# Exponent shifts fetched two half-units earlier in three transfers, stacking in pieces, and weighing in one run

## The edit

`AHEAD` becomes 8. The negated, turned maxima are written by four small VectorE instructions, each to 32 columns of a tile of 8 partitions by 128, where one instruction wrote 128 partitions by 32; with this the rows of a block take 3 transfers where they took 16. The rows of a block are issued in the even units. `stack` is cut into five pieces, four of 6 transfers and one for the values, given out in five successive units. In TensorE's order the two weighings of a unit, with their sums, both stand in the second half of the next unit; before, the first stood there, and the second in the first half of the unit after that.

```diff
--- before.py
+++ after.py
@@ -580,7 +580,7 @@
     BLOCKS = IU // 2
     QUERIES = NPIX // 4
     WAVES = 2 * IU
-    AHEAD = 6
+    AHEAD = 8
     FILLS = 2 * HG
     NST = 2
     TILES = NPIX // P
@@ -590,8 +590,9 @@
     NQKV = 6 * GROUPS
     FIRST = 6
     STACKED = 16 * (6 * HG + 1)
-    ROWS = 16 * 4 * (P // ROW)
-    TURN = 3
+    ROWS = 16 * 3
+    TURN = 2 + P // ROW
+    PIECES = 4
 
     ctx = ExitStack()
     with ctx:
@@ -620,7 +621,7 @@
         mxp = [N.sb(f"mxp{e}", [P, 2, HG, HALVES]) for e in range(2)]
         top = N.sb("top", [P, ROW])
         top_turned = N.sb("top_turned", [P, ROW])
-        shift = N.sb("shift", [P, ROW], F16)
+        shift = N.sb("shift", [2 * HG, P], F16)
 
         ex = [[[N.sb(f"ex{p}{e}{s}", [P, BANK]) for s in range(HG)] for e in range(2)]
               for p in range(2)]
@@ -730,35 +731,35 @@
                 wait(sp, stored, 16 * b)
                 sp.dma_start(xr[:, :, :], image_tile(x_in, b)).then_inc(r_loaded, 16)
 
-            def stack(m, g):
+            def stack(m, g, piece):
                 e = g % 2
-                if in_prologue(m):
-                    sp.wait_ge(lo_staged, 4 * g + 4)
+                units_before = IU * (m - 1) + IU // GROUPS * (g + 1)
+                if piece == PIECES:
+                    wait_both(sp, (v_staged, 6 * m + 2 * g + 2), (pv_ready, 2 * units_before))
+                    sp.dma_start(v[g][:, :, :], vstaged[:, :, :]).then_inc(stacked[g], 16)
+                    return
+                part = piece // 2
+                if piece == 0:
+                    wait_both(sp, (exp_ready, FILLS * units_before), (lo_staged, 12 * m + 4 * g + 2))
                 else:
-                    wait_both(sp, (lo_staged, 12 * m + 4 * g + 4), (v_staged, 6 * m + 2 * g + 2))
-
-                wait(sp, pv_ready, 2 * (IU * (m - 1) + IU // GROUPS * (g + 1)))
-                for h in range(HG):
+                    sp.wait_ge(lo_staged, 12 * m + 4 * g + 2 * part + 2)
+                dst, parts = ((qst, (0, 1, 0)), (kst, (0, 0, 1)))[part]
+                for h in range(piece % 2 * HG // 2, (piece % 2 + 1) * HG // 2):
                     low, high = [r for r in range(4) if r != h and r != (0 if h == HG - 1 else HG - 1)]
-                    for dst, part, parts in ((qst, 0, (0, 1, 0)), (kst, 1, (0, 0, 1))):
-                        for r, s in zip((h, low, high), parts):
-                            sp.dma_start(dst[g][r * HEAD:(r + 1) * HEAD, h, :],
-                                         staged[e][part][s][h * HEAD:(h + 1) * HEAD, :]
-                                         ).then_inc(stacked[g], 16)
-                if in_prologue(m):
-                    sp.wait_ge(v_staged, 2 * g + 2)
-                sp.dma_start(v[g][:, :, :], vstaged[:, :, :]).then_inc(stacked[g], 16)
+                    for r, s in zip((h, low, high), parts):
+                        sp.dma_start(dst[g][r * HEAD:(r + 1) * HEAD, h, :],
+                                     staged[e][part][s][h * HEAD:(h + 1) * HEAD, :]
+                                     ).then_inc(stacked[g], 16)
 
             def load_rows(b, x):
                 sp.wait_ge(turned, TURN * (BLOCKS * b + x + 1))
                 g, q0 = x // 4, x % 4 * QUERIES
-                for a in range(P // ROW):
-                    for w in range(2):
-                        for h0, h1, at in ((0, HG - 1, HG - 1), (HG - 1, HG, 0)):
-                            q = q0 + w * P + a * ROW
-                            sp.dma_start(qst[g][at * HEAD:at * HEAD + 1, h0:h1, q:q + ROW],
-                                         shift[a * ROW + w * HG + h0:a * ROW + w * HG + h1, :]
-                                         ).then_inc(row_loaded[x % 2], 16)
+                for w in range(2):
+                    q = q0 + w * P
+                    sp.dma_start(qst[g][3 * HEAD:3 * HEAD + 1, 0:HG - 1, q:q + P],
+                                 shift[w * HG:w * HG + HG - 1, :]).then_inc(row_loaded[x % 2], 16)
+                sp.dma_start(qst[g][0:1, HG - 1, q0:q0 + QUERIES], shift[HG - 1:2 * HG:HG, :]
+                             ).then_inc(row_loaded[x % 2], 16)
 
             def prologue():
                 load_x(0)
@@ -766,24 +767,27 @@
                     sp.dma_start(stage_w[n].rearrange("p (k n) -> p k n", k=KC),
                                  w.rearrange("(k p) n -> p k n", p=P)).then_inc(w_loaded[n], 16)
                 sp.dma_start(bo[:, :], b_o).then_inc(c_loaded, 16)
-                stack(0, 0)
-                stack(0, 1)
+                for piece in range(PIECES + 1):
+                    stack(0, 0, piece)
+                for piece in range(PIECES + 1):
+                    stack(0, 1, piece)
                 sp.wait_ge(w_low, 4)
                 load_r(0)
                 load_x(1)
                 sp.wait_ge(rows_set, 4 * GROUPS)
                 load_rows(0, 0)
-                stack(0, 2)
+                for piece in range(PIECES + 1):
+                    stack(0, 2, piece)
 
             def unit(b, u, qkv=True):
-                if u == 2 and not in_prologue(b):
-                    stack(b, 2)
-                if u % 2 and has_wave(b, 2 * u - 1):
-                    load_rows(*((b, (u + 1) // 2) if u < IU - 1 else (b + 1, 0)))
-                if u == 12 and qkv:
-                    stack(b + 1, 0)
-                if u == 18 and qkv:
-                    stack(b + 1, 1)
+                if u <= PIECES and not in_prologue(b):
+                    stack(b, 2, u)
+                if 8 <= u <= 8 + PIECES and qkv:
+                    stack(b + 1, 0, u - 8)
+                if 16 <= u <= 16 + PIECES and qkv:
+                    stack(b + 1, 1, u - 16)
+                if u % 2 == 0 and has_wave(b, 2 * u - 1):
+                    load_rows(*((b, u // 2 + 1) if u < IU - 2 else (b + 1, 0)))
 
             def epilogue(b):
                 sp.wait_ge(o_added, 6 * (b + 1))
@@ -995,13 +999,13 @@
                     else:
                         scores(b, u, e, 2)
                     scores(b, u, e, 3)
-                    if lagging(b, u, 2 - e):
-                        weigh(*before(b, u, 2 - e), 1 - e)
+                    if e == 1 and lagging(b, u, 1):
+                        weigh(*before(b, u, 1), 0)
+                        weigh(*before(b, u, 1), 1)
                     if has_wave(b, 2 * u + e):
                         wave(b, 2 * u + e)
 
             def epilogue(b):
-                weigh(b, IU - 2, 1)
                 weigh(b, IU - 1, 0)
                 weigh(b, IU - 1, 1)
                 for i in range(6):
@@ -1073,8 +1077,10 @@
                     shifted = BLOCKS // 2 * b + (x - 1) // 2
                     if not (isinstance(b, int) and b == 0 and x == 0):
                         dve.wait_ge(row_loaded[(x - 1) % 2], ROWS * (shifted + 1))
-                    nc.vector.tensor_scalar(shift[:, :], top_turned[:, :], -1.0, None, ALU.mult
-                                            ).then_inc(turned, 1)
+                    for a in range(P // ROW):
+                        nc.vector.tensor_scalar(shift[:, a * ROW:(a + 1) * ROW],
+                                                top_turned[a * ROW:a * ROW + 2 * HG, :], -1.0, None, ALU.mult
+                                                ).then_inc(turned, 1)
 
             def invert_sum(b, x, step):
                 at = INVERSE * (BLOCKS * b + x)
```

## The program it belongs to

```python
x = x + _L0_conv_ref(_gn(x), ...)                 # stage 1
t = _to_tokens(x)                                  # 1024 tokens of 384
t = t + _L1_attn_ref(_ln_t(t), Wq, Wk, Wv, Wo, bo) # stage 2
t = t + _L1_ffn_ref(_ln_t(t), ...)                 # stage 3

def _L1_attn_ref(x, Wq, Wk, Wv, Wo, bo):           # H = 12 heads, HD = 32
    q = (x @ Wq.T).reshape(b, n, H, HD).transpose(0, 2, 1, 3)   # k and v alike
    scores = jnp.einsum('bhqd,bhkd->bhqk', q, k) * SCALE
    probs = jax.nn.softmax(scores, axis=-1)
    out = jnp.einsum('bhqk,bhkd->bhqd', probs, v)
    return out.transpose(0, 2, 1, 3).reshape(b, n, c) @ Wo.T + bo
```

## The kernel as it stood

| what | value |
|---|---|
| time, median of 3 runs | 3753.39 us (3748.05 to 3753.74) |
| the profiled execution's own time | 3763.35 us |
| its span | 3761.4 us |
| PE (TensorE) busy | 2824.3 us, 75% |
| DVE (VectorE) busy | 1778.2 us, 47% |
| ACT (ScalarE) busy | 1586.8 us, 42% |
| POOL (GpSimd) busy | 1369.0 us, 36% |
| maximum over a wave (DVE, line 1062) | 384 times, 2286 ns each |
| exponential of a tile (ACT, line 1226) | 1536 times, 596 ns each |
| sum of a pair of tiles (POOL, line 1350) | 768 times, 1294 ns each |

### Its profile

One profiled execution on the slowest core, in us unless ns is written; L12 is line 12 of the kernel. 1 busy time (PEld: TensorE's weight loads), 2 busy tenths in 40 slices (PEclk: granted clock), 3 DMA queues, 4 the chain that ended last, 5 costly groups with the idle time before them and its releaser, 6 DMA issues. The chain is left out here.

```text
span 3761.4 us, 65040 instructions
## 1 busy us (share of the span) xinstructions
PE 2824.3 (75%) x23600; PEld 1366.2 (36%) x23600; DVE 1778.2 (47%) x2072; ACT 1586.8 (42%) x2582; POOL 1369.0 (36%) x1096
## 2 busy tenths in 40 slices
PE   5997566776776767667667666767666599999999
PEld 4553223333332433333333333334222244444444
DVE  6763454545546445445545545544443233333332
ACT  3231244454444435435445444444433344444443
POOL 2231244544444445445445445544444211110110
PEclk9898768888888888888888888888887799999999
DMA  3331301001101002000110110100100211111000
GB/s 120 114 125 70 121 23 41 24 24 55 43 12 64 24 24 75 23 24 24 65 34 24 52 28 19 57 24 24 57 1 1 84 34 34 34 33 31 22 30 34
DMA packets 96285, 164.49 MB, mean 44 GB/s; under 512 B 41217, under 2 KB 45118, under 8 KB 94974
## 3 DMA queue, kind: packets, MB, share of 16 engines
q1 hardware_dynamic: 95998, 160.66, 13.7%
HBM read 59.13 MB, written 37.75 MB: 26 GB/s over the span
## 5 line engine op out<-in xcount | busy, mean ns | idle before, releaser
L1350 POOL TENSOR_TENSOR b_pair<-b_ex 128x512 f32<-128x512 f32 x768 | 973.7, 1294 | 1247.6 <-ACT b_ex L1226 1246.2
L1062 DVE TENSOR_REDUCE b_mxp<-b_mx 128x4 f32<-128x2048 f32 x384 | 877.7, 2286 | 1128.1 <-PE b_mx L915 1128.1
L1226 ACT ACTIVATE b_ex<-b_st 128x512 f32<-128x512 f32 x1536 | 867.1, 596 | 1252.3 <-PE b_st L899 1239.9
L899 PE MATMUL b_st<-b_qst,b_kst 97*128 97x256 f16 (+1 forms) x3072 | 616.5, 311 | 739.2 <-DMA b_qst<-b_shift 650.9
L899 PEld LDWEIGHTS b_st<-b_qst,b_kst 97*128 97x128 f16 (+1 forms) x3072 | 260.4, 106 | 1106.9 <-issue 639.9
L932 PE MATMUL b_pv<-b_ex,b_v 128*32 128x256 f32 x6144 | 451.4, 415 | 0.0
L1516 PE MATMUL c_hid<-c_z,c_wi 128*128 128x512 f16 x1728 | 406.2, 381 | 11.3 <-DVE c_z L1588 11.3
L1531 PE MATMUL c_acc<-c_gs,c_wo 128*128 128x512 f16 x1728 | 404.0, 379 | 0.0
L1595 DVE TENSOR_TENSOR c_gs<-c_g,c_gs 128x512 f16<-128x512 f32 x192 | 132.8, 692 | 482.2 <-ACT c_gs L1668 482.2
L1664 ACT ACTIVATE c_g<-c_hid,c_bias 128x512 f32<-128x512 f32 x192 | 131.4, 684 | 363.2 <-PE c_hid L1516 363.1
L940 PE MATMUL b_pv<-b_pair,b_ones 128*32 128x256 f32 x3072 | 252.3, 403 | 0.8 <-POOL b_pair L1350 0.8
(11 more groups left out here) (162 smaller groups left out, 2630.0 us busy)
## 6 DMA issues: line engine op xcount, KB each, us to landing
a_x<-in_x SPq DMA_DIRECT2D x8, 1536.0 KB, 6.4
a_ob<-a_x SPq DMA_DIRECT2D x8, 1536.0 KB, 7.1
after_conv<-a_ob SPq DMA_DIRECT2D x24, 512.0 KB, 2.6
b_xl<-after_conv SPq DMA_DIRECT2D x8, 1536.0 KB, 6.9
b_qst<-b_staged0q SPq DMA_DIRECT2D x192, 64.0 KB, 2.0
b_kst<-b_staged0k SPq DMA_DIRECT2D x192, 64.0 KB, 2.0
b_v<-b_vstaged SPq DMA_DIRECT2D x24, 512.0 KB, 3.6
b_xr<-after_conv SPq DMA_DIRECT2D x8, 1536.0 KB, 6.9
```

The costliest lines, as they stand in the source:

```text
L899: last = nc.tensor.matmul(st[n % NST][:, j * QUERIES:(j + 1) * QUERIES], kst[g][0:depth, s, kt * P:(kt + 1) * P], qst[g][0:depth, s, q0:q0 ...
L1062: nc.vector.reduce_max(mxp[x % 2][:, w // 2, :, w % 2], mx[:, :, :], AX_X).then_inc(mx_taken, 1)
L1226: nc.scalar.activation(ex[u % 2][e][s][:, :], st[n % NST][:, :], ACT.Exp, scale=SCALE).then_inc(exp_ready, 1)
L1350: nc.gpsimd.tensor_tensor(pair[u % 2][s][:, :], ex[u % 2][0][s][:, :], ex[u % 2][1][s][:, :], ALU.add).then_inc(pair_ready, 1)
```

## A guess before measuring

The prediction took TensorE's wait for the rows of shifts, 6.9 us per block, plus slow clock behind it, as the bound; at 16.5 us per block, 96 x 9.1 = 874 us less gives 2,880 us, 8 times in 10 between 2,790 and 2,975.

## On the chip

The edit saved 18.7% of the run time.

The changed kernel takes 3052.34 us, the median of 4 runs (3049.25 to 3057.63), beside 3753.56 us before in the same comparison: a ratio of 0.813, with a 95% interval of 0.8109 to 0.8152. It is 701 us faster. The forecast was 2,880 us, so 172 us of the expected gain did not come.

What follows compares the result with a forecast made beforehand.

Steps and rivals of the forecast that it cites:

- the wait for the rows of shifts: Attention stage, head of every block: TensorE's 6.9 us wait, 650.9 us over 95 blocks, should vanish with three transfers and more lead.
- the idle cost clock as well: After each wait, first scores to wave take 5.37 us against 3.96 per later half; 1.4 us more back per block.
- a block in the middle of an image: Attention stage: a block of about 25.6 us falls to 16.5 us; 15.9 if all four halves ran at 3.96 us.
- a little waiting of the waves: First halves of about 2.4 us barely exceed a 2.29 us maximum, so waves wait a little, most where VectorE normalises.
- the step that took TensorE for the limit everywhere: Attention stage: VectorE needs 12.9 us per block of 25.6, ScalarE 11.4, GpSimd 12.0, so TensorE stays the limit.
- the uneven halves: Weighing in one run saves a few TensorE switches but leaves first halves short, about 2.4 us.
- The way to the other side: Every wave waits for a whole maximum: 9.2 us per block against 8.3 gained, ending at 3,840 us; slower given 0.02.

## Review

### Why the prediction was right about the cause, and 172 us too low

**Right: the wait for the rows of shifts was the limit, and it vanished.** TensorE had waited 651 us for them over 95 blocks; in the changed kernel's trace nobody waits for them. The main cause of the 701 us is the cut from sixteen transfers a block, at 0.675 us each on one queue, to three: the three transfers alone, in the kernel before, took it from 3754.8 to 3073.2 us, 682 us less. The lead of eight halves alone, with sixteen transfers, reached 3211.1 us, 544 us less: each of the two removes most of the wait by itself, but with the lead alone TensorE still waited 208 us for the rows, nearly all of it behind the stacking on the same queue. The lead and the pieces of stacking together add 71 us to the three transfers: with the old places of the weighing kept, all the rest of the change took 3001.8 us.

The Trainium skill, in "DMA: Bandwidth & Descriptors", section "Issuing engines are not separate DMA queues", says that the time a sequencer takes to initiate a transfer is usually small relative to the transfer. Here it was not small: the rows were of 0.1 to 0.2 KB, each issue took 0.675 us, and sixteen came to 10.8 us a block. With the three transfers alone, the issue of a last row took 0.59 us of the 1.67 us from its start to the scores that waited for it (1508.04 to 1509.71).

**Right: the idle cost clock as well.** The low clock held for 811 us of the attention stage before and holds for 167 us after, by the granted clocks recorded between the first and the last scores. The mean granted clock of the stage rose from 0.83 to 0.95.

**Right: a block in the middle of an image.** It was forecast at 16.5 us, from four halves of 3.96 us and a little waiting of the waves. Units 7 to 21 take 8.14 us on average, 16.3 a block, and 7.92, 15.8 a block, with the weighings back in their old places, so that the little waiting came from the run of weighings as forecast.

**Wrong: the step that took TensorE for the limit everywhere, from busy shares over a long window, and priced all blocks at 16.5 us.** The prediction named the place, saying that waves would wait most where VectorE normalises the next image, but gave it no term of its own in the sum. VectorE's 12.9, ScalarE's 11.4 and GpSimd's 12.0 us per block were means over whole images. But most of their normalising work for the next image is bunched in the first seven of the 24 units. These take 79.5 us an image (mean of seven images) where 57.7 was forecast at 8.25 a unit: 152 us in seven images. The stage as a whole takes 1736 us where 96 x 16.5 = 1584 was forecast, also 152 us more, so the heads of the images are, in sum, its whole error: the other units and the last image come out even. The remaining 20 us are mostly in the stage's length before, put at 96 x 25.6 = 2458 us where it took 2441.

**Why the profile before did not show the heads.** The wait for the rows lay over them. Before, units 0 to 6 took 13.0 us each and units 7 to 21 took 12.8, hardly a difference; after, 11.4 and 8.1. The run without the square root shows it outright: it gives back 36.7 us in the changed kernel (3015.7 us) and nothing in the kernel before (3749.6 beside 3747.2 us), where the wait for the rows grew from 651 to 670 us in its place. A unit in which ScalarE had nearly 5 us more to do (1.48 of squares, 0.69 of root, twice 1.28 of tables) cost nothing as long as the rows were later still.

**What the heads consist of.** They stand 157 us over units of 8.14 in seven images. The loads of tables around the root are 37 us of time, the squares and the upper halves of the normalised values another 20 (2995.5 us with both cut down). In five images TensorE has a gap of 2.1 to 2.8 us where the loop over the images returns, 12.5 us in all, and in unit 0 ScalarE waits 20.4 us in all behind the four small writings of the shifts (last section). The other parts, by the traces, are VectorE's and GpSimd's work for the normalisation (GpSimd is busy 9.8 of the 9.9 us of unit 1 with ScalarE cut down) and the matmuls at the low clock behind each wait. How the rest divides among all these was not tried and stays open.

The Trainium skill, in "ScalarE: Activation LUTs", section "What ACT_TABLE_LOAD costs", gives 1283 ns for a load, and 2.66 us for a switch with the drain that it counts to it. The load agrees: 1283 ns, in all 14 that precede the root. The drain is not to be seen in this trace: a load that starts at 1365.12 is followed by the root at 1366.42. By the Trainium skill's 2.66 us, 28 switches would make 74 us (an estimate). Leaving them out measured 37 us.

**Half right: the uneven halves.** The prediction said that weighing in one run leaves first halves of about 2.4 us, hardly more than a maximum of 2.29, and that waves would wait a little. They do: the short half takes 2.8 us and TensorE's waves wait 67.5 us for maxima in all, 34.0 with the old places. But the sum counted this inside a block that was to gain all the same, and never asked what this part of the change does alone. It loses: with the weighings back in their old places the kernel takes 3001.8 us, 50 us less. The loss is in the plain units (23 us) and, unforeseen, in the last image (20 us). That image has no projection, so that a short half holds little but scores and waits for exponentials and for the maximum. Behind such halves TensorE's clock falls in every second unit from the seventh on: seven such units take 9.2 to 9.4 us and their neighbours 7.8; with the old places all of these take 7.5, and the clock does not fall in that image. The eight low stretches are some 12 of the 20 us (an estimate, 8 times 1.5).

**The way to the other side** (every wave waiting for a whole maximum, 3,840 us) was the right mechanism at a small part of its size: 67.5 us of waiting in all, where 96 x 9.2 = 883 us were supposed.

### What to carry to other kernels

Where many tiny transfers feed a wait, count their issues on the queue: fewer transfers remove the wait, while a longer lead hides it only as far as the queue has room. Before pricing what stays when a regular wait goes, look at each position of the loop by itself, and ask what else was late in that time: a busy share over whole images averages the bunched work away, and a wait of 7 us can hide what is shorter. And when a change has several parts, price each alone; a part that moves work from one half to the other has to leave the short half longer than what the other engines do in it.

### What the runs showed of the hardware that was not expected

The four small writings of the shifts, which take 0.17 us each at the median, took 3.88 us together in unit 0 of an image, where GpSimd was adding almost without a break (timeline of the changed kernel):

```profile
1352.04 1.30 POOL L1334 TENSOR_TENSOR b_xs<-b_z 128x512 f32<-128x512 f32 x1 [1.89 <-ACT b_z L1189]
1352.09 3.88 DVE L1081 TENSOR_SCALAR b_shift<-b_top_turned 8x32 f16<-8x32 f32 x4 [0.15 <-DVE b_top_turned L1075]
1353.42 1.29 POOL L1337 TENSOR_TENSOR b_xs<-b_xs,b_z 128x512 f32<-128x512 f32 x1
1354.67 2.48 POOL L1356 TENSOR_TENSOR b_pair<-b_ex 128x512 f32<-128x512 f32 x2
```

In a block in the middle of an image, at 1442.52 us, where GpSimd was idle until the end of them, the same four took 0.77 us. Three of the four at 1352.09 us took 1.28, 1.14 and 1.20 us and ended within 0.04 us of the end of an addition on GpSimd; the other took 0.17. The longest in the whole run took 1.285 us, about as long as one addition (1.30 us). The Trainium skill, in "SBUF — State Buffer", section "Who interferes with whom", says that a VectorE operation of this kind can contend with GpSimd for a shared pair of ports, and that the later of the two waits until the other instruction has ended; these rows agree with it. So four small instructions may wait several times where one waits once: the one writing of the kernel before took at most 0.707 us, and 1.039 with the lead alone. Behind them ScalarE waited 3.2 us in unit 0 for the attended values; with the lead alone, and one writing, that unit takes 8.5 us, and 11.0 in the changed kernel (11.1 with the weighings back in their old places). It hangs on where the writings fall: with the three transfers alone there are four too, but in unit 1, where they take 3.0 us on average, and unit 0 takes 8.4 us. That the four writings make up all of the difference in unit 0 was not tried by itself.
